# Attention banks evacuated whole by two engines, a reciprocal cut in four, and a later output projection

### Which function is being tuned?

```python
def attn(inputs):                       # 16 heads of 64
    q, k, v = (split_heads(inputs @ W + b) for W, b in ((Wq, bq), (Wk, bk), (Wv, bv)))
    scores = jnp.einsum('bhqd,bhkd->bhqk', q, k) * scale + slopes[:, None, None] * rel
    ctx = jnp.einsum('bhqk,bhkd->bhqd', jax.nn.softmax(scores, axis=-1), v)
    return ctx.transpose(0, 2, 1, 3).reshape(B, S, E) @ Wo + bo
def ffn(x):                             # weights in {-1, 0, 1}, a scale for each output
    h = silu(tlin(x, w1_w, w1_s)) * tlin(x, w2_w, w2_s)     # 1024 -> 4096
    h = gelu(tlin(h, h1_w, h1_s))                           # 4096 -> 4096
    h = gelu(tlin(h, h2_w, h2_s))
    return tlin(h, w3_w, w3_s)                              # 4096 -> 1024
xn = layernorm(x)
x = x + attn(xn) + ffn(xn)
```

### What does the change do?

At the end of a group ScalarE copies all of bank 3 to `CA` and VectorE all of bank 4 to `CB`; before, VectorE made four copies of half a bank each. `norm` becomes a generator of which one step runs in each event: two copies that bring the sums of exponentials to the right partitions of `DN`, the reciprocal in four pieces of 128 columns, two multiplications of half the partitions each, and the addition to Q. The projection of a block is queued at a count of six events from the end of its last `norm`. Its residual tiles are loaded two ahead over the boundary between blocks. `DN` takes the room of the fourth `W12` buffer, so the FFN weights have three buffers, loaded three ahead.

```diff
--- before.py
+++ after.py
@@ -124,12 +124,13 @@
     XV = [sb(f"XV{i}", [128, 8, 128], BF16, DYN_AT + 16384 + 2048 * i) for i in range(4)]
     Wq = sb("Wq", [128, 8, 1024], BF16, DYN_AT)
     eT = [sb(f"eT{i}", [128, 512], BF16, DYN_AT + 1024 * i) for i in range(6)]
-    CT = [sb(f"CT{i}", [128, 512], F32, DYN_AT + 6144 + 4096 * i) for i in range(2)]
-    DN = [sb(f"DN{i}", [128, 512], F32, DYN_AT + 8192 + 4096 * i) for i in range(2)]
+    CA = [sb(f"CA{i}", [128, 512], F32, DYN_AT + 6144 + 4096 * i) for i in range(2)]
+    CB = [sb(f"CB{i}", [128, 512], F32, DYN_AT + 8192 + 4096 * i) for i in range(2)]
+    DN = [sb(f"DN{i}", [128, 512], F32, 45056 + 2048 * i) for i in range(2)]
     TH = [sb(f"TH{i}", [128, 512], F32, DYN_AT + 14336 + 2048 * i) for i in range(2)]
     HO = [sb(f"HO{i}", [128, 512], BF16, DYN_AT + 18432 + 1024 * i) for i in range(3)]
     AC = [sb(f"AC{i}", [128, 512], F32, DYN_AT + 21504 + 2048 * i) for i in range(2)]
-    W12 = [sb(f"W12{i}", [128, 2, 8, 128], BF16, 32768 + 4096 * i) for i in range(4)]
+    W12 = [sb(f"W12{i}", [128, 2, 8, 128], BF16, 32768 + 4096 * i) for i in range(3)]
     Wo = sb("Wo", [128, 8, 1024], BF16, 49152)
     HB = [sb("HBa", [128, 32, 1024], BF16, 65536), sb("HBb", [128, 32, 1024], BF16, 0)]
     WB = [sb(f"WB{i}", [128, 32, 128], BF16, 131072 + 8192 * i if i < 2 else Q_AT + 8192 * (i - 2))
@@ -149,7 +150,7 @@
 
     l_x, l_c, l_wk, l_wv, l_wq, l_wo = (lanes("l_x", 3), lanes("l_c", 1)[0], lanes("l_wk", 4),
                                         lanes("l_wv", 4), lanes("l_wq", 1)[0], lanes("l_wo", 1)[0])
-    l_w12, l_ho, l_xt, l_ac = lanes("l_w12", 4), lanes("l_ho", 3), lanes("l_xt", 2), lanes("l_ac", 2)
+    l_w12, l_ho, l_xt, l_ac = lanes("l_w12", 3), lanes("l_ho", 3), lanes("l_xt", 2), lanes("l_ac", 2)
     l_hb, l_wb, l_ua, l_uo = lanes("l_hb", 8), lanes("l_wb", 6), lanes("l_ua", 3), lanes("l_uo", 3)
 
     bank_free = [None] * 8
@@ -332,10 +333,10 @@
 
     def load_w12(j):
         if j < 64:
-            POOL.dma(l_w12[j % 4], W12[j % 4][:, :, :, :], w12[j % 32])
+            POOL.dma(l_w12[j % 3], W12[j % 3][:, :, :, :], w12[j % 32])
 
     POOL.wait(t_kv)
-    for j in range(4):
+    for j in range(3):
         load_w12(j)
     POOL.dma(l_wo, Wo[:, :, :], WD["Wo"].rearrange("(d p) j -> p d j", p=128))
     PE.wait(t_wq)
@@ -376,12 +377,12 @@
         for T in range(2):
             for hid in range(32):
                 j = T * 32 + hid
-                PE.wait(l_w12[j % 4].tok())
+                PE.wait(l_w12[j % 3].tok())
                 for tl in range(2):
                     u = n_u[0]
                     n_u[0] += 1
                     tc = 2 * T + tl
-                    W = W12[j % 4]
+                    W = W12[j % 3]
                     th, ho = TH[u % 2], HO[u % 3]
                     x = [XN[:, 0, d, tc * 512:(tc + 1) * 512] for d in range(8)]
                     b1 = take()
@@ -403,26 +404,27 @@
                     SP.dma(l_ho[u % 3], h_d[T][:, hid, tl * 512:(tl + 1) * 512], ho[:, :])
                     if tl == 1:
                         POOL.wait(tok)
-                        load_w12(j + 4)
+                        load_w12(j + 3)
                     yield WHOLE
                 if hid == 31:
                     t_hstore[T] = [l.tok() for l in l_ho]
 
     t_ctx = {}
-    n_a = [0]
     acc_tok = {}
 
+    xt_in = deque()
+
+    def load_xt(k):
+        if k < 32:
+            qc, fo = divmod(k, 8)
+            a = k % 2
+            SP.wait(l_ac[a].tok(), t_qdone)
+            xt_in.append((a, SP.dma(l_xt[a], AC[a][:, :], xT[fo][:, qc * 512:(qc + 1) * 512])))
+
     def wo(qc):
-        def load(fo):
-            a = n_a[0] % 2
-            n_a[0] += 1
-            SP.wait(l_ac[a].tok(), t_qdone)
-            t = SP.dma(l_xt[a], AC[a][:, :], xT[fo][:, qc * 512:(qc + 1) * 512])
-            return a, t
-        nxt = [load(0), load(1)]
         PE.wait(l_wo.tok(), *[t_ctx[P, qc] for P in range(NP)])
         for fo in range(8):
-            a, t_x = nxt.pop(0)
+            a, t_x = xt_in.popleft()
             bank = take()
             tok = yield from mms(bank, 512, [(Wo[:, P, fo * 128:(fo + 1) * 128],
                                               Q[:, P, qc * 512:(qc + 1) * 512]) for P in range(NP)])
@@ -431,8 +433,7 @@
                 AC[a][:, :], BK[bank], cv[:, 152 + fo:153 + fo], AC[a][:, :], ALU.add, ALU.add))
             SP.wait(t)
             acc_tok[fo, qc] = SP.dma(l_ac[a], acc_d[fo, qc], AC[a][:, :])
-            if fo + 2 < 8:
-                nxt.append(load(fo + 2))
+            load_xt(8 * qc + fo + 2)
             yield WHOLE
 
 
@@ -445,21 +446,40 @@
     s_bank = deque([0, 1, 2])
     n_e = [0]
     t_av = [None] * 6
-    cd_tok = [None, None]
+    t_norm = [None, None]
+    wo_at = deque()
     n_g = [0]
     pend = deque()
 
-    def norm():
-        qc, P, i, t, _ = pend.popleft()
+    def norm(qc, P, i, t_a, t_b):
+
+        DVE.wait(t_a)
+        t = DVE.do(lambda e: e.tensor_copy(DN[i][0:64, :], CA[i][64:128, :]))
+        yield
+        DVE.wait(t_b)
+        t2 = DVE.do(lambda e: e.tensor_copy(DN[i][64:128, :], CB[i][0:64, :]))
+        yield
+        DVE.wait(t, t2)
+        for c in range(4):
+            t = DVE.do(lambda e, c=c: e.reciprocal(DN[i][:, 128 * c:128 * c + 128], DN[i][:, 128 * c:128 * c + 128]))
+            yield
         DVE.wait(t)
-        t = DVE.do(lambda e: e.reciprocal(DN[i][:, :], DN[i][:, :]))
+        DVE.do(lambda e: e.tensor_tensor(CA[i][0:64, :], CA[i][0:64, :], DN[i][0:64, :], ALU.mult))
+        t = DVE.do(lambda e: e.tensor_tensor(CA[i][64:128, :], CB[i][64:128, :], DN[i][64:128, :], ALU.mult))
+        yield
         DVE.wait(t)
-        t = DVE.do(lambda e: e.tensor_tensor(CT[i][:, :], CT[i][:, :], DN[i][:, :], ALU.mult))
-        DVE.wait(t)
-        t_ctx[P, qc] = DVE.do(lambda e: e.tensor_scalar(Q[:, P, qc * 512:(qc + 1) * 512], CT[i][:, :],
-                                                        cv[:, 144 + P:145 + P], None, ALU.add))
-        if all((p, qc) in t_ctx for p in range(NP)):
-            urgent.append(wo(qc))
+        t_norm[i] = t_ctx[P, qc] = DVE.do(lambda e: e.tensor_scalar(
+            Q[:, P, qc * 512:(qc + 1) * 512], CA[i][:, :], cv[:, 144 + P:145 + P], None, ALU.add))
+
+    def norm_step():
+        if pend:
+            try:
+                next(pend[0])
+            except StopIteration:
+                pend.popleft()
+                qc = len(t_ctx) // NP - 1
+                if len(t_ctx) % NP == 0:
+                    wo_at.append([6, qc])
 
     def qk(ev):
         qc, P, kt = ev
@@ -505,14 +525,16 @@
             i = n_g[0] % 2
             n_g[0] += 1
             while len(pend) >= 2:
-                norm()
-            DVE.wait((PE.sem, PE.n), t_qdone)
-            DVE.do(lambda e: e.tensor_copy(CT[i][0:64, :], BK[3][0:64, :]))
-            bank_free[3] = DVE.do(lambda e: e.tensor_copy(DN[i][0:64, :], BK[3][64:128, :]))
-            DVE.do(lambda e: e.tensor_copy(CT[i][64:128, :], BK[4][64:128, :]))
-            t = bank_free[4] = DVE.do(lambda e: e.tensor_copy(DN[i][64:128, :], BK[4][0:64, :]))
-            pend.append([qc, P, i, t, 0])
-
+                norm_step()
+            tok = (PE.sem, PE.n)
+            ACT.wait(tok, t_norm[i], t_qdone)
+            bank_free[3] = ACT.do(lambda e: e.copy(CA[i][:, :], BK[3]))
+            DVE.wait(tok, t_norm[i], t_qdone)
+            bank_free[4] = DVE.do(lambda e: e.tensor_copy(CB[i][:, :], BK[4]))
+            pend.append(norm(qc, P, i, bank_free[3], bank_free[4]))
+
+    load_xt(0)
+    load_xt(1)
     fill.append(ffn1())
     credit = 0.0
     prev = None
@@ -525,15 +547,16 @@
         if prev is not None:
             av(prev)
         prev = cur
-        for p in pend:
-            p[4] += 1
-        if pend and pend[0][4] >= 3:
-            norm()
+        norm_step()
+        if wo_at:
+            wo_at[0][0] -= 1
+            if wo_at[0][0] == 0:
+                urgent.append(wo(wo_at.popleft()[1]))
         pump(k // 2)
     av(prev)
     t_attn = (PE.sem, PE.n)
     while pend:
-        norm()
+        norm_step()
 
 
     slabs = []
@@ -552,7 +575,7 @@
         for c in range(8):
             SP.dma(l_hb[c], HB[T][:, 4 * c:4 * c + 4, :], h_d[T][:, 4 * c:4 * c + 4, :])
 
-    last_wo = urgent.pop()
+    last_wo = wo(3)
     load_h(0, t_attn)
     for s in range(2):
         load_wb(s, t_attn)
```

### What does the profiler show before the change?

One profiled execution on the slowest core, in us unless ns is written; L12 is line 12 of the kernel. 1 busy time (PEld: TensorE's weight loads), 2 busy tenths in 40 slices (PEclk: granted clock), 3 DMA queues, 4 the chain that ended last, 5 costly groups with the idle time before them and its releaser, 6 DMA issues.

```text
span 3413.6 us, 36407 instructions; the slowest of 8 cores (3396.3 to 3413.6 us)
## 1 busy us (share of the span) xinstructions
PE 3158.3 (93%) x14311; PEld 1337.7 (39%) x14592; DVE 574.9 (17%) x782; ACT 905.3 (27%) x1347; POOL 154.5 (5%) x256
## 2 busy tenths in 40 slices
PE   4769989988988987799999999999999999999999
PEld 2334323322322322344444444444444444444444
DVE  3431343343343344100000000000000000000001
ACT  2224766766766763000000000000000000000000
POOL 1110000000000000000000000000000000000000
PEclk9989999999999998899999999999999999999999
DMA  5242223223222325654444444448644444444443
GB/s 124 74 92 49 51 55 78 56 48 77 57 55 64 67 50 127 147 105 74 75 78 77 79 74 74 74 80 211 140 75 74 74 77 76 81 76 74 74 90 87
DMA packets 78294, 279.31 MB, mean 82 GB/s; under 512 B 8368, under 2 KB 24880, under 8 KB 57648
## 3 DMA queue, kind: packets, MB, share of 16 engines
q0 software_dynamic: 34208, 192.95, 32.8%
q1 hardware_dynamic: 43920, 84.01, 7.8%
HBM read 436.31 MB, written 33.55 MB: 138 GB/s over the span
## 4 chain that ended last, share of the span: by engine, by line
PE 88%; DVE 5%; DMA 3%; issue 2%; ACT 1%; POOL 0%; DVEq 0%; SPq 0%; ACTq 0%; POOLq 0%
PE PS L595 58%; PE PS L165 19%; PE PS L500 6%; PE PS L476 5%; DMA Wv<-Wv 1%; DMA h_d<-HO 1%; DVE DN L455 1%; DVE DN L513 1%; DVE DN L511 1%; DVE CT L512 1%; DVE CT L510 1%; DMA Wq<-Wq 1%; DVE xnb L285 0%; PE PS L296 0%; DVE st L271 0%
## 5 line engine op out<-in xcount | busy, mean ns | idle before, releaser
L595 PE MATMUL PS<-HBb,WB 128*128 128x512 bf16 x4516 | 990.2, 379 | 7.6 <-ACT HBb L607 2.7
L595 PE MATMUL PS<-HBa,WB 128*128 128x512 bf16 x4515 | 990.0, 379 | 7.6 <-ACT HBa L607 2.7
L488 ACT ACTIVATE eT<-PS,p 128x512 bf16<-128x512 f32 x972 | 620.8, 686 | 339.8 <-PE PS L476 339.0
L595 PEld LDWEIGHTS PS<-HBa,WB 128*128 128x128 bf16 x4608 | 450.7, 98 | 546.9 <-issue 3.6
L595 PEld LDWEIGHTS PS<-HBb,WB 128*128 128x128 bf16 x4608 | 450.7, 98 | 546.8 <-issue 3.6
L165 PE MATMUL PS<-XN,W 128*128 128x512 bf16 x1988 | 611.4, 393 | 33.6 <-DVE HO L400 27.9
L500 PE MATMUL PS<-eT,V 128*128 128x512 bf16 x956 | 301.1, 387 | 75.7 <-DVE DN L513 69.9
L620 DVE SCALAR_TENSOR_TENSOR UO<-PS,cv,UO 128x512 f32<-128x512 f32 x32 | 24.0, 750 | 1935.9 <-PE PS L595 1831.2
L607 ACT ACTIVATE HBa<-PS,cv 128x1024 bf16<-128x1024 f32 x64 | 71.3, 1114 | 926.3 <-PE PS L595 926.3
L607 ACT ACTIVATE HBb<-PS,cv 128x1024 bf16<-128x1024 f32 x64 | 71.3, 1114 | 800.3 <-PE PS L595 800.3
L165 PEld LDWEIGHTS PS<-XN,W 128*128 128x128 bf16 x2048 | 164.1, 99 | 273.7 <-issue 156.2
(11 more groups left out here) (48 smaller groups left out, 724.2 us busy)
## 6 DMA issues: line engine op xcount, KB each, us to landing
WB<-h1sl POOLq DMA_DIRECT2D x64, 1024.0 KB, 8.2
WB<-h2sl POOLq DMA_DIRECT2D x64, 1024.0 KB, 8.1
W<-w POOLq DMA_DIRECT2D x64, 512.0 KB, 5.7
xin<-xk SPq DMA_DIRECT2D x32, 512.0 KB, 4.0
h_d<-HO SPq DMA_DIRECT2D x128, 128.0 KB, 2.4
WB<-w3sl POOLq DMA_DIRECT2D x16, 1024.0 KB, 8.1
AC<-xT SPq DMA_DIRECT2D x32, 256.0 KB, 3.5
acc_d<-AC SPq DMA_DIRECT2D x32, 256.0 KB, 3.5
```

What stands on the lines that cost most here:

```text
L488: t = bank_free[bank] = ACT.do(lambda e, bank=bank, slot=slot, h=h: e.activation(eT[slot][:, :], BK[bank], AF.Exp, bias=p2[:, h * 32 + kt: ...
L595: f = lambda e, o=o, W=W, c=c, n=n, src=src: e.matmul(o, W[:, c, :], src[:, c, n * 512:(n + 1) * 512], start=(c == 0), stop=(c == 31))
```

### What were the times without the change?

| | us |
|---|---|
| median of 3 runs | 3418.27 (3413.06 to 3887.64) |
| the profiled execution | 3415.14 |
| its span on the slowest core | 3413.6 |
| TensorE busy | 3158.3 (93%) |
| ScalarE busy | 905.3 (27%) |
| VectorE busy | 574.9 (17%) |
| TensorE busy from 1460 to 3413 | 1935.03 of 1953 |

### What happened to the run time?

| | before | after |
|---|---|---|
| median | 3417.85 us (4 runs) | 3299.28 us (4 runs) |
| profiled execution | 3415.14 | 3301.3 |
| its span | 3413.6 (core 0) | 3299.8 (core 4) |
| TensorE busy | 3158.3 | 3124.6 |
| VectorE busy | 574.9 | 556.2 |

(In a few executions, all over 3500 us, the granted clock was lower whatever the kernel: they are in the medians and in no ratio, and of the run with the projection queued at once they are two of four, so that its median is 3424.22 us.) The first scores matmul starts at 307.6 us before and at 306.2 us after, the first weight load of the big layers at 1414.4 and at 1299.8; behind that both kernels need the same time, 1999 and 2000 us. So the whole gain lies in the attention stage and its tail.

The account below looks back on a forecast made before the run. The prediction took TensorE to bound the attention stage (838 us busy of 960), with ScalarE next and slack. Its sum was 3418 - 54 (group ends) - 17 (Q) - 8 (clock) + 2 = 3341 us, range 3312 to 3380.

Parts of the forecast that it names:

- the wait for the normalised Q: Before the output projection in the attention stage: TensorE's 16.9 us wait goes nearly whole, counted as 17 us saved.
- how much of the clock comes back: Windows from 440 to 1280 us: the lowered clock costs about 34 us, of which a quarter, 8 us, returns.
- what remains at a group end: V products at attention group ends: about 0.7 us of wait at each of 32 ends, 22 us; 54 us saved.
- "+ 2" of the sum: Last figure in the forecast's sum: 2 us added, with no term named for it.
- the later projection: Output projection: queued after the normalisation, the reason given for its 16.9 us wait going nearly whole.
- The tail stayed: Tail: 27.9 us wait behind output stores stays; residual tiles save perhaps 3 us, the lost weight buffer may cost that.
- The feared slowing by ScalarE's copies: Attention: ScalarE copies hold back exponentials, TensorE waits about 2 us each end, tail weights 20 us late: 3430 us; slower 0.02.

### Why was the prediction wrong in size, and where it was right?

The change made the kernel 118 us faster (3417.85 to 3299.28 us); the prediction said 77 us, 3341 us, with a range of 3312 to 3380. It had the mechanism, and two terms of its sum too small.

**The main cause.** TensorE stopped at the end of each attention group for the copies out of the two banks that sum the products with V, and ran at a lower clock after some of these stops. The waits fell from 75.7 to 11.3 us, 64.4 us of the gain; the clock gave 33.7 us, seen in TensorE's busy time for the same matmuls (3158.3 to 3124.6 us); the wait for the normalised Q, 16.9 us, went. With the four half-bank copies alone put back, the kernel took 3394.57 us, with 72.3 us of waits and a busy time of 3168.2 us; a kernel with the new copies and as many matmul records had 3139.1, 29 us less. The clock's share is not all of the bank copies: it also fell behind the three waits for Q (3.8, 6.6 and 6.6 us), as from 820 to 840 us, where it was 0.83.

**The step that failed: how much of the clock comes back.** The prediction had read from the windows that the clock cost about 34 us between 440 and 1280 us, and then gave back "a quarter of it, 8 us", for which it had no row. All of it came back: the clock was 0.94 to 0.97 in the windows of 120 us from 440 to 1160 before and 0.99 or 1.00 after. That the loss follows the stops, and nothing else that the change removed, was shown by a kernel with the four half copies in which TensorE did 8 useless matmuls in the place of each stop: with 248 matmuls more it took 3379.64 us, not more than the 3394.57 without them, at a clock of 1.00, and from 310 to 1210 us its busy time was 0.2206 us a matmul against 0.2276. The Trainium skill, in "TensorE: Matmul & The Clock Gate", Part 1, says that the default state of the clock is the throttled one and activity releases it. The traces agree: with the half copies, after a stop of 2.81 us, TensorE, busy through the whole 5 us from 765 to 770, did 16 matmuls at a mean clock of 0.66, between the levels of 1.2 and 2.4 GHz, and in the next 5 us, busy throughout, 25 at 1.00. But not every stop was followed by a fall. The 26 us that the forecast left out are the largest part of the error of 42 us.

**The second size: what remains at a group end.** The prediction left 0.7 us of wait at each of 32 ends, 22 us; 11.3 us remained. The size of a wait was right and the number of ends wrong: 15 waits have a name, 10.5 us in all, 0.7 us each, and at most ends TensorE did not wait. The 0.7 us also does not follow from the figures beside it: a copy of 0.7 us behind a reciprocal piece of 0.84, with the next use of the bank 1.3 us later, leaves 0.24. That is 10 us of the error. The two together are 36 us. The other 6 are small: 4.8 us between the profiled executions (113.8 us) and the medians (118.6), and the "+ 2" of the sum, for which the prediction names no term, against 1.5 us more of waits in the tail.

**Right.** The wait of 16.9 us for the normalised Q went. But the reason named, the later projection, is not the one that is needed: with the projection queued at once the time was the same (ratio 0.9651 against 0.9655), and the wait 1.8 us, since the normalisation then ends with a step of 0.49 us. The tail stayed, with a wait of 31.5 us for output stores (27.9 before): one store landed after 38.6 us, while the loads of the next layer's input kept the DMA engines full (share 1.01 from 1220 to 1260 us). The feared slowing by ScalarE's copies did not come: TensorE waited for the exponentials 1.5 us in the whole stage, 1.4 before.

**Where the parts of the change stand.** They are not additive. With the steps and the late projection but the old copies, the ratio to the kernel before was 0.9915; with the new copies but the normalisation in one block and the projection queued at once it was 0.9902; with both it is 0.9655. Alone the two halves give 29 and 33 us, together 118. In the second of these kernels, at the group end read in its trace, the copy that frees the bank stood behind a block of VectorE work of 6.4 us, which the new form makes longer by two copies and one multiplication; TensorE waited 32.5 us before the V products, 22.3 for Q and 8.3 for the FFN, and its busy time was 28 us higher. In the first it was 72.3 us of waits and 29 us of clock. Either cause of long stops is enough to lose nearly all of the clock's share, so it is won only when both are gone. Inside the evacuation the number of copies in a row matters most: with both whole banks copied by VectorE the ratio was 0.975, with 22.1 us of waits, none over 1.3 us, and a busy time 3.5 us above the 3139.1 us. Inside the normalisation the four reciprocal pieces matter least: with one reciprocal of 3.345 us in its own step the ratio was 0.9667, an interval that overlaps that of the changed kernel.

**Open.** Which stops are followed by a lower clock: one of 1.91 us was, and of several of 2.8 us some were and some not. What in the block counts most, its length or the event it falls in, was not parted: the normalisation in one go was tried only together with the projection queued at once, so the later projection may still matter with it. The residual tiles fetched ahead and the third weight buffer were not tried by themselves; TensorE's waits in the tail changed by less than 4 us, and none for FFN weights shows.

### What carries over to other kernels?

When short stops recur on a TensorE-bound stage, price them as wait plus clock: read the granted clock in narrow windows behind the stops, count matmuls there, and give the whole of the loss back if the change takes all long stops away, but almost none if one cause of them stays (here 34 us came back with both causes gone, under 6 with either left; 35 stops of at most 1.3 us cost 3.5 us of busy time). A bank that TensorE wants again is freed by one whole copy per engine, with no long operation in the same queue ahead of it; divide the rest of the work over later steps. Such a pair of measures has to be judged together, as each by itself may show a third of the gain or less.

### What did the runs show of the hardware that was not expected?

- A VectorE copy from a PSUM bank takes as long for 64 partitions as for 128: 0.677 to 0.695 us for 64x512 before, 0.686 us for 128x512 after. So four half copies cost twice two whole ones.
- The added copies of 64x512 f32 from SBUF to SBUF took 0.42 us, against 0.69 from PSUM. The Trainium skill, in "VectorE: DVE Perf Modes", Why PSUM operands drop a tier, says that a PSUM operand holds an f32 operation at the single rate, where SBUF to SBUF can use both read ports; these two numbers agree with it in kind.
- ScalarE's plain copy of 128x512 f32 from PSUM took 0.586 us, less than its exponential of the same size to bf16 (0.685 us) and than VectorE's copy (0.686 us).
- A reciprocal of 128 columns took 0.926 us in the mean, of 512 columns 3.345: four pieces cost 3.70 us, 0.36 us more than one.
